# A decoder of two layers on 8 cores: the last phase moved into self-attention's pipeline

## The diff under test

phase_self and phase_last become one phase, phase_self_last. The steps of the last phase stand among those of self-attention in each engine's order, which a new table AT sets for all engines, and x4 stays in SBUF. The last part has one set of buffers instead of four, laid into room that earlier phases kept, and two PSUM banks (w0, w1); for that the two score tiles shrink from 1024 to 512 columns, one head each, and maxima and exponentials are made head by head. The normalisation (x - mean) * rstd moves from VectorE to ScalarE, as x * rstd + shift, with the shift made on GpSimd. h of the batches after the first is rounded on GpSimd instead of VectorE, and three of the steps that split the keys into bf16 parts move to GpSimd too. The clearing of semaphores between the two phases goes.

```diff
@@ phase_self becomes phase_self_last @@
-def phase_self(nc, K, x2, hs, x4s, kvs):
+def phase_self_last(nc, K, x2, hs, kvs, out, s_out):
...
+        y5, yb = tile(first_room, 0), tile(first_room, 1)
+        ym, yT = tile(cT_room, 0), tile(cT_room, 1)
+        qt = cT_room[:, 2 * TILE:2 * TILE + NT * H * 8].rearrange("p (h e) -> p h e", e=8)
+        qe, qk, qo = [tile(kv_room, n) for n in range(3)]
+        kvc = kv_room[0:V, 3 * TILE:3 * TILE + 2 * D]
...
+        S = [ctx.enter_context(nc.psum_tensor(f"c_s{r}", [P, 512], F32)) for r in range(2)]
+        w0, w1 = [ctx.enter_context(nc.psum_tensor(f"c_w{k}", [P, 512], F32)) for k in range(2)]
...
@@ order: one table of places for all engines @@
+        AT = {"qk": 13174, "mt": [52170, 52291], "v": 15557,
+          "s2": [55670, 56145, 56351, 57978, 60186, 60567, 61973, 62408, 64014, 64653, 65610, 67484, 70100, 71172, 71956, 72976],
+          "st": [21375, 25402, 32138, 35383], "av": [60681, 67395, 72987], "ao": 73471,
+          "s1": [35813, 35818, 37482, 37529, 37885, 39486, 42969, 44609, 45892, 46510, 46859, 46943, 47233, 47801, 50549, 51043],
+          "back": 74209, "oturn": 75600, "down": 4667, "proj": 76099, "turn": 9011, "mr_act": [51647, 53636],
+          "q1": 11994, "k1": 20719,
+          "ex": [53751, 54210, 59559, 59790, 60324, 60923, 61477, 61779, 64259, 64481, 67221, 69872, 71432, 73015, 73128, 73759],
+          "so_act": [22927, 31340, 35585, 35959], "oT": 74308, "hq": 308, "oxT": 75769, "xT": 11108,
+          "qb": 12794, "kb": 17647, "mr_dve": [51796, 52856], "vs": 20195, "qa": [18367, 19062], "h": 11900,
+          "so_dve": [24271, 25822, 38454, 38940],
+          "mx": [39141, 39163, 39318, 39409, 39570, 40189, 40587, 42631, 46956, 47999, 48867, 49149, 49426, 49434, 49480, 49961],
+          "o": 77455, "x3": 3853, "x4": 77944, "xn": 4952, "mparts": 50922, "qparts": 59344, "rstd": 44059,
+          "xb": 59376, "kmag": [2524, 11028], "kout": 2650, "kln": 11731, "kpow": 11866, "kmax": 13960,
+          "kexp": 15217, "kkeys": 25151, "ksort": [26792, 38924, 38935, 38960, 50676], "kchosen": 51740,
+          "kfocus": 52135, "stats0": 78664, "xm": 79264, "KV": 90301, "qmag": 87945, "qmax": 90213,
+          "qkeys": 90694, "qsort": 97157, "qchosen": 97511, "qfocus": 100207, "z": 108864, "rz": 114753,
+          "y": 114757, "x5": 114938, "stats1": 115912, "yn": 113028, "x6": 118074,
+          "yturn": [83920, 100515, 106918, 114179], "xq": 84908, "kv": 88317, "yp": 102695, "xp": 110028,
+          "xM": 118696, "yT": [81475, 100232, 109072, 115196], "qout": 81697, "qln": 88498, "qpow": 89981,
+          "qexp": 91983, "yrstd": [120238, 144200], "yb": 153676, "ldh": 395062, "ldx": 438203,
+          "stkeys": 480485, "ldkeys": 482790, "store": 525890, "h0": 958, "ka": [25999, 26028],
+          "krest": 60183}
+        PERIOD = 38477
+
+        def schedule(steps):
+            order = sorted((at + PERIOD * u, at, u) for at in steps for u in range(OWN))
+            for _, at, u in order:
+                steps[at](u)
...
@@ SyncE @@
+            def load_keys(u):
+                if u == 0:
+                    sp.wait_ge(s_kvs, 32)
+                else:
+                    sp.wait_ge(s_kv, u)
+                sp.dma_start(kvc, kvs[u * V:(u + 1) * V, :]).then_inc(s_kvc, 16)
+
+            def store(u):
+                sp.wait_ge(s_x6, u + 1)
+                sp.dma_start(rows(out, u), yb).then_inc(s_out[u % CH], 16)
...
@@ GpSimd @@
-                pool.wait_ge(s_ve[p], i + 1)
-                pool.tensor_tensor(rstd[p][:, :], rstd[p][:, :], half[:, :], ALU.pow).then_inc(s_rs[p], 1)
+                pool.wait_ge(s_ve[p], 2 * i + 1)
+                pool.tensor_tensor(rstd[p][:, :], rstd[p][:, :], half[:, :], ALU.pow).then_inc(s_ve[p], 1)
+                pool.wait_ge(s_ve[p], 2 * i + 2)
+                for t in range(NT):
+                    pool.tensor_scalar(shift[p][:, t:t + 1], mv[p][:, t, 0:1], rstd[p][:, t:t + 1], -1.0,
+                                       ALU.mult, ALU.mult).then_inc(s_rs[p], 1)
...
+            def rounded_h(u):
+                p, i = u % 2, u // 2
+                if u == 0:
+                    return
+                if u == 1:
+                    pool.wait_ge(s_h2[0], 1)
+                pool.wait_ge(s_h[p], 16 * (i + p))
+                pool.tensor_scalar(h[p][:, :, :], h[p][:, :, :], g[:, 2:3], QMAX, ALU.mult,
+                                   ALU.min).then_inc(s_h1[p], 1)
+                pool.wait_ge(s_h1[p], i + 1)
+                pool.tensor_scalar(h[p][:, :, :], h[p][:, :, :], -QMAX - 1.0, MAGIC, ALU.max,
+                                   ALU.add).then_inc(s_h2[p], 1)
+
+            def k_rest(p, i):
+
+                kh = kf[p][:, :, :].rearrange("p t (h e) -> p (t h) e", h=H)
+                slot = [Ks[p][:, :, :, n * HD:(n + 1) * HD].rearrange("p t h e -> p (t h) e") for n in range(3)]
+                pool.wait_ge(s_k1[p], i + 1)
+                pool.tensor_tensor(kh, kh, slot[0], ALU.subtract).then_inc(s_kr[p], 1)
+                pool.wait_ge(s_kr[p], 2 * i + 1)
+                pool.tensor_tensor(slot[1], kh, zero[:, :].unsqueeze(2).to_broadcast([P, NT * H, HD]),
+                                   ALU.add).then_inc(s_kr[p], 1)
+                pool.wait_ge(s_kr[p], 2 * i + 2)
+                pool.tensor_tensor(slot[2], kh, slot[1], ALU.subtract).then_inc(s_k3[p], 1)
...
@@ ScalarE @@
+            def exponentials(p, i, hh):
+                n, r = (2 * i + p) * STEPS + hh // 2, hh % 2
+                act.wait_ge(s_s2[r], n + 1)
+                if n >= NE:
+                    act.wait_ge(s_av[n % NE], n // NE)
+                elif n < 2:
+                    act.wait_ge(s_kf, KEYS_DONE)
+                act.activation(E[n % NE][:, r, :, :], S[r][:, :], ACT.Exp).then_inc(s_ex[r], 1)
...
+            def normed(p, i):
+                act.wait_ge(s_rs[p], 2 * i + 2)
+                for t in range(NT):
+                    act.activation(xn[p][:, t, :], x3[p][:, t, :], ACT.Identity, bias=shift[p][:, t:t + 1],
+                                   scale=rstd[p][:, t:t + 1]).then_inc(s_xn[p], 1)
...
@@ VectorE @@
-            def normed(p, i):
-                for t in range(NT):
-                    dve.wait_ge(s_rs[p], i + 1)
-                    dve.tensor_scalar(xn[p][:, t, :], x3[p][:, t, :], mv[p][:, t, 0:1], rstd[p][:, t:t + 1],
-                                      ALU.subtract, ALU.mult).then_inc(s_xn[p], 1)
...
-            def k_parts(p, i):
-
-                kh = kf[p][:, :, :].rearrange("p t (h e) -> p (t h) e", h=H)
-                sl = slots(Ks[p])
+            def k_again_first(p, i):
                 dve.wait_ge(s_k1[p], i + 1)
-                dve.tensor_tensor(kh, kh, sl[:, :, 0, :], ALU.subtract).then_inc(s_kr[p], 1)
                 again(p, Ks[p], slice(3, 6, 2), 0, s_kk)
-                dve.wait_ge(s_kr[p], 2 * i + 1)
-                dve.tensor_copy(sl[:, :, 1, :], kh).then_inc(s_kr[p], 1)
+
+            def k_again_second(p, i):
                 dve.wait_ge(s_kr[p], 2 * i + 2)
-                dve.tensor_tensor(sl[:, :, 2, :], kh, sl[:, :, 1, :], ALU.subtract).then_inc(s_kk[p], 1)
                 again(p, Ks[p], slice(4, 5), 1, s_kk)
...
+            def maxima(p, i, hh):
+                n, r = (2 * i + p) * STEPS + hh // 2, hh % 2
+                dve.wait_ge(s_s1[r], n + 1)
+                dve.tensor_reduce(mr[p][:, :, hh:hh + 1].rearrange("p t h -> p h t"),
+                                  S[r][:, :].rearrange("p (h t s) -> p h t s", h=1, t=NT),
+                                  axis=AX_X, op=ALU.max, negate=True).then_inc(s_mx[r], 1)
...
+            def last_result(u):
+                dve.wait_ge(s_ypr, 2 * u + 2)
+                dve.wait_ge(s_yb, u + 1)
+                dve.tensor_tensor(yb, w1[:, :].rearrange("p (t d) -> p t d", t=NT), yb, ALU.add).then_inc(s_x6, 1)
...
@@ TensorE @@
+            def scores(p, i, hh):
+
+                n, r = (2 * i + p) * STEPS + hh // 2, hh % 2
+                if hh == 0:
+                    pe.wait_ge(s_qe0[p], 4 * i + 4)
+                    pe.wait_ge(s_qe1[p], 4 * i + 4)
+                if hh >= 2:
+                    pe.wait_ge(s_mx[r], n)
+                elif n >= STEPS:
+                    pe.wait_ge(s_ex[r], n)
+                for t in range(NT):
+                    last = pe.matmul(S[r][:, t * T:(t + 1) * T], QS[p][:, hh, t * P:(t + 1) * P], KS[p][:, hh, :],
+                                     start=True, stop=True)
...
+
+            def turn_in(u):
+                pe.wait_ge(s_ym, 4 * u + 2)
+                if u:
+                    pe.wait_ge(s_yT, TURNS4 * u)
+                else:
+                    pe.wait_ge(s_kvo, KT - FIRST_KV)
+                y_turn(ym)
+
+            def query_product(u):
+                pe.wait_ge(s_yT, TURNS4 * u + 1)
+                if u:
+                    pe.wait_ge(s_x6, u)
+                y_project(K.Xq).then_inc(s_xq, 1)
...
@@ the caller @@
```

(153 more changed lines are left out.)

540 lines of the change are left out of this document (150 added, 390 removed), and 9 rows, old and new, of the table AT.

## The computation

```python
    x = x + _L0_attn_ref(_layernorm(x, axis=-1), L0_attn_Wq, ...)
    x = x + _L0_xattn_ref(_layernorm(x, axis=-1), ctx_1024)
    x = x + _L0_ffn_ref(_layernorm(x, axis=-1), L0_ffn_clip_x, ...)
    x = x + _L1_attn_ref(_layernorm(x, axis=-1), L1_attn_Wq, ...)
    x = x + _L1_xattn_ref(_layernorm(x, axis=-1), ctx_1024, ctx_1024, ...)
    x = x + _L1_ffn_ref(_layernorm(x, axis=-1), L1_ffn_w_freq_real, ...)

    # _L0_ffn_ref, its end
        h = _act_fake_quant(jax.nn.silu(gate) * up, clip_down[0])
        return jnp.einsum('bsi,hi->bsh', h, _weight_fake_quant(w_down))

    # _L1_attn_ref: 16 heads of 16
        scores = jnp.einsum('bhse,bhte->bhst', q, k) * scale
        attn = jax.nn.softmax(scores, axis=-1)
        out = jnp.einsum('bhst,bhte->bhse', attn, v)
        return out @ Wp.T + bp

    # _L1_xattn_ref: linear attention over 77 context rows
        q = _focus(q, focusing_factor)      # leaky |x|, log, power, softmax, times the mean
        k = _focus(k, focusing_factor)
        qh = _topk_sparsify(qh)             # the 11 largest of each head's 16
        kh = _topk_sparsify(kh)
        z_inv = jnp.einsum('bnd,bd->bn', qh, k_mean) + EPS
        kv = jnp.einsum('bnc,bnd->bcd', kh / sqrt_l, vh / sqrt_l)
        y = jnp.einsum('bnc,bcd->bnd', qh, kv) / z_inv[..., None]
        return y @ Wp.T

    # _L1_ffn_ref: a filter in the frequency domain; the kernel has it as one 256 x 256 matrix M
```

## Baseline

| | |
|---|---|
| median of 3 runs | 1729.44 us (1726.88 to 1740.67) |
| the profiled execution, its own time | 1725.67 us |
| its span, slowest core | 1723.9 us (cores: 1718.5 to 1723.9 us) |
| TensorE busy | 1540.3 us, 89% |
| VectorE busy | 1220.2 us, 71% |
| ScalarE busy | 949.1 us, 55% |
| GpSimd busy | 802.4 us, 47% |
| mean granted TensorE clock | 0.953 to 0.958 over the cores |

### Its profile

The page is one execution under the profiler, slowest core; times in us unless marked ns, Lnnn a source line. Parts: engine busy times, 40 slices in busy tenths (PEclk is TensorE's granted clock), DMA queues, the critical chain, the costliest instruction groups (busy, mean ns, idle before and its releaser), DMA issues. The chain is left out here.

```text
span 1723.9 us, 31512 instructions; the slowest of 8 cores (1718.5 to 1723.9 us)
## 1 busy us (share of the span) xinstructions
PE 1540.3 (89%) x10024; PEld 1195.0 (69%) x10024; DVE 1220.2 (71%) x3426; ACT 949.1 (55%) x2442; POOL 802.4 (47%) x1677
## 2 busy tenths in 40 slices
PE   6699999999999999999999969999967878886686
PEld 5588888888888888888888854444445656664575
DVE  4366777777777767676666456999967887773696
ACT  2355556565555556565555538889943544553342
POOL 3556465565656465565646325798621111210122
PEclk9899999999999999999999979999977998998698
DMA  5335343423323232323322127322210031000110
GB/s 144 83 105 144 108 128 93 116 76 90 98 74 101 85 101 80 106 77 86 101 74 76 51 90 203 97 82 74 61 49 25 7 91 56 7 19 13 37 49 31
DMA packets 223390, 137.52 MB, mean 80 GB/s; under 512 B 76162, under 2 KB 220714, under 8 KB 223226
## 3 DMA queue, kind: packets, MB, share of 16 engines
q1 hardware_dynamic: 221562, 134.66, 27.5%
q10 hardware_dynamic: 1664, 0.86, 0.2%
HBM read 93.85 MB, written 41.63 MB: 79 GB/s over the span
## 5 line engine op out<-in xcount | busy, mean ns | idle before, releaser
L1023 PE MATMUL a_f<-a_xT,a_Wqgv 128*128 128x256 f32 x768 | 178.9, 383 | 0.1
L465 POOL TENSOR_TENSOR a_rstd<-a_mv,a_lneps 128x4 f32<-128x4 f32 x96 | 19.3, 201 | 311.0 <-DVE a_mv L766 310.3
L1023 PEld LDWEIGHTS a_f<-a_xT,a_Wqgv 128*128 128x128 f32 x768 | 141.1, 190 | 23.0 <-issue 6.3
L758 DVE BATCH_NORM_STATS2 a_stats<-a_x 128x6 f32<-128x256 f32 x384 | 134.1, 411 | 8.5 <-DMA a_x<-in_x 8.5
L504 POOL TENSOR_TENSOR a_Xb<-a_Xb,a_outer 32x14 f32<-32x14 f32 (+6 forms) x448 | 114.2, 255 | 35.1
L500 POOL TENSOR_TENSOR a_outer<-a_Xb,a_Gb 32x14 f32<-32x14 f32 (+6 forms) x448 | 112.2, 251 | 35.3
L1503 PE MATMUL b_g<-b_xT,k_wg 128*128 128x512 bf16 (+1 forms) x384 | 115.8, 383 | 14.0 <-DVE b_h L1456 13.1
L1456 DVE SCALAR_TENSOR_TENSOR b_h<-b_u,b_su,b_si 128x512 f32<-128x512 f32 (+1 forms) x128 | 92.8, 740 | 32.5 <-ACT b_si L1406 20.4
L1443 DVE TENSOR_REDUCE b_parts<-b_h 128x1 f32<-128x1024 f32 x96 | 115.7, 1207 | 0.0
L1503 PE MATMUL b_u<-b_xT,k_wu 128*128 128x512 bf16 (+1 forms) x384 | 115.1, 381 | 0.0
L706 ACT COPY a_x1T<-a_g 128x512 f32<-128x512 f32 x64 | 37.5, 586 | 125.8 <-PE a_g L1169 125.8
(11 more groups left out here) (370 smaller groups left out, 4300.9 us busy)
## 6 DMA issues: line engine op xcount, KB each, us to landing
a_x<-in_x SPq DMA_DIRECT2D x64, 256.0 KB, 3.9
a_xT<-in_xT SPq DMA_DIRECT2D x64, 256.0 KB, 4.3
xn_scratch<-a_xno SPq DMA_DIRECT2D x64, 256.0 KB, 2.2
b_x<-xn_scratch SPq DMA_DIRECT2D x21, 512.0 KB, 4.0
a_U_rows<-a_U SPq DMA_DIRECT2D x64, 128.0 KB, 1.8
a_N<-a_N_rows SPq DMA_DIRECT2D x32, 256.0 KB, 2.8
a_M<-a_M_rows SPq DMA_DIRECT2D x32, 256.0 KB, 3.3
h_scratch<-b_h SPq DMA_DIRECT2D x8, 768.0 KB, 6.9
```

What stands on the lines that cost most here:

```text
L758: dve.bn_stats(stats[n][p][:, t, :], x[s][:, t, :]).then_inc(s_st[n], 1)
L1023: last = pe.matmul(bank[:, at:at + T], Wqgv[:, m, k, :], xT[s][:, k, :], start=k == 0, stop=k == ND - 1)
```

## On the chip

The edit cost 2.4% of the run time.

The change made the kernel slower: 1778.92 us, the median of 4 runs (1772.91 to 1892.99), against 1735.06 us for the kernel before, the median of its 4 runs, one more than above. The ratio is 1.0245, with a 95% interval from 1.0168 to 1.0322. In some executions one half of the chip ran at a lower granted clock and took longer; the ratios leave these out, one of the four here (without it the median is 1774.6 us) and three of the four of the kernel with smaller score tiles further down.

The account below looks back on a forecast made before the run. TensorE was taken to bound the merged phase: 7 x 42 us of batches + 81 us fill + 43 us tail = 418 us against 465, so 1729 - 47 = 1682 us, stated as 1685 us, between 1660 and 1716.

Parts of the forecast that it names:

- TensorE sets the period, 41 us at best; I take 42: Merged phase: TensorE's work of about 31 + 9.6 us a batch sets the period, taken as 42 us with waits.
- TensorE's work: Merged phase: self-attention's about 31 us plus the last part's 9.6 us at full clock, about 41 us a batch.
- Halved maxima add little: Self-attention's maxima on VectorE, made head by head: 1.22 us per 1024 elements before, halving them adds little.
- GpSimd's rounding: Rounding of h in self-attention: VectorE is spared 1.01 + 0.96 us a batch, GpSimd stays under 25 us.
- The rival named in the forecast: Single-buffered last chain and halved score banks together set a 49 us period, kernel 1732 us; within 1% 0.11, slower 0.06.
- Granted clock: Merged phase: the granted clock should stay near full, as busy TensorE keeps it in self-attention before the change.
- The tail: End of the kernel: the last batch's chain adds some 43 us, in place of the last phase's 127 us.
- The forecast's own base: Self-attention before the change: 36.7 us a batch, 338 us in all, leaving 81 us for one batch as fill.

## Looking back

### Why the prediction was wrong

The changed kernel took 1778.9 us, where 1685 us was forecast, with 1660 to 1716 us as the range; it is 2.45% slower than before. The main cause is that the period of the merged pipeline is 53.7 us a batch, from one x4 (the end of self-attention) to the next, because TensorE stands still for some 12 us of every batch. The forecast had 42 us; before the change it was 34.8 us by this measure. Seven times 18.9 us are 132 us lost; the shorter tail gave back 88 us and the head lost 3.

**The step that failed: "TensorE sets the period, 41 us at best; I take 42".** The 41 us were TensorE's work of both phases added up, and one microsecond more was allowed for waiting; the steps of the one phase were to fill the gaps of the other. The work was right, the waiting was not. On core 0 from 1350 to 1550 us TensorE is busy 77% of the time in the changed kernel, 40.6 us of a batch of 52.7 us, at a granted clock of 0.90. The other 12.1 us are waits. The runs take the longer batch apart like this. The table is of core 4; the cores differ by up to 1.5 us a batch with their granted clocks. The terms are taken in this order, and another order could size them otherwise.

| kernel | first and last x4, us | a batch, us | added |
|---|---|---|---|
| before the change | 1346.0, 1586.0 | 34.3 | |
| before, with score tiles of one head only | 1349.4, 1622.6 | 39.0 | +4.7 |
| changed, without the last part, h rounded on VectorE | 1343.2, 1622.0 | 39.8 | +0.8 |
| the same with the last part in it | 1345.8, 1697.0 | 50.2 | +10.4 |
| the changed kernel (h rounded on GpSimd) | 1350.9, 1722.4 | 53.1 | +2.9 |

The +0.8 us hold all else that the change did to self-attention: the new order, the normalisation on ScalarE, the key parts on GpSimd. The largest term is the last part itself: 10.4 us. The forecast priced its TensorE work at 9.6 us a batch and let about half of it vanish in idle time. It did not vanish. In kernel time, the merged last part adds 1751.9 - 1635.9 = 116 us to a kernel without it; as a phase of its own it had 127 us. So merging by itself gained some 11 us, where 47 us were expected of the whole change. The smaller score tiles cost 34 us when put alone into the kernel before, and the rounding on GpSimd 23 us in the changed one. With h on VectorE and two steps of the order moved, the merged kernel took 1734.3 us, ratio 1.0007: as much as before, not less. On core 0, from 1350 to 1550 us, the kernel without the last part and the one with it, both with h on VectorE:

```profile
1350.00:1550.00 200.00, 158.52 (x1417) 106.93 (x1415) 122.16 (x240) 100.82 (x155) 46.59 (x55) 0.94 0.11 34
```
```profile
1350.00:1550.00 200.00, 158.68 (x1332) 118.83 (x1330) 146.34 (x451) 106.71 (x180) 56.39 (x80) 0.95 0.12 37
```

TensorE is busy 79% of the time in both: 31.2 us of a batch of 39.4 us, then 40.0 us of 50.4 us. The last part's work did fill gaps, and its own steps opened as many. Without it TensorE waited 23.1 us of these 200 us for the maxima; with it these are 4.0 us, and the last part's transposes (L2407) and products (L2415) wait 20.6 us for what ScalarE and VectorE have to make first:

```profile
PE c_w L2407 <- ACT k_cT L1937: 8.8, 7, 1.8
PE c_w L2407 <- DVE k_kv L2191: 7.1, 4, 2.1
...
PE c_s L2331 <- DVE c_mr L2069: 4.0, 9, 0.9
PE c_w L2407 <- DVE k_kv L2216: 2.9, 3, 1.2
...
PE c_w L2415 <- ACT k_cT L1906: 1.8, 4, 0.5
```

Each engine takes its steps in a fixed order, and the step at the head waits while steps behind it are ready. Moving just two steps out of such places, with no work changed, took 2.5 us off a batch and brought the kernel to 1758.0 us. What each of the other waits costs, and what more buffers or another order would give, was not tried.

**"Halved maxima add little" failed.** With nothing but the smaller score tiles the kernel before took 1762 us (one execution, no interval) against 1728 us. The forecast counted instruction time, 1.2 us of VectorE a batch. But with tiles of one head TensorE and VectorE hand over twice as often, and each tile covers half as much work: TensorE's waits for the maxima grew from 5.0 to 19.9 us in 200 us. They are four times as many (40 instead of 10), and the longest went from 0.5 to 1.6 us. The kernel without the last part has the same wait (23.1 us). In the merged kernel it is down to 4.0 us, so the 4.7 us a batch are the price in self-attention by itself; what two-head tiles would give back in the merged kernel was not run.

**GpSimd's rounding was priced by GpSimd's own time only.** The forecast held that GpSimd stays under 25 us a batch, which is about right (busy 95.9 us in 200 us, 25.3 us a batch), and took 2 us off VectorE. The two roundings take 5.46 + 5.38 us on GpSimd, 1.01 + 0.96 us on VectorE, and during them some VectorE steps stand still: a cast of 128 x 32 took 4.93 us instead of 0.25, ending 0.09 us after the rounding. TensorE's waits for the steps behind that cast are 14.0 us in 200 us, 3.7 us a batch. With h rounded on VectorE again the cast took 0.25 us in every batch, these waits were gone, and the kernel took 1751.9 us against 1774.6 us. The granted clock rose with it, from 0.90 to 0.95, but TensorE's busy time a batch went only from 40.6 to 40.0 us. The Trainium skill says on the page "SBUF — State Buffer", section "Who interferes with whom", that VectorE's second pair of SBUF ports is also GpSimd's only one and that whoever issues first has it for the whole instruction; that casts and copies on VectorE can take it, that an operation with two SBUF inputs contends with a GpSimd instruction that reads SBUF, and that reductions never do. The trace agrees in which steps are held and not in how long: the held steps were that cast, in the kernel without the last part a difference of two SBUF tiles (4.10 us instead of 0.21), and a two-input step of the last part (up to 4.29 us instead of 0.42), while five reductions from PSUM took 3.12 us beside a rounding, as usual. But only the cast was held to the rounding's end; the two-input steps went on 1.0 to 1.2 us before it.

**The rival named in the forecast, 1732 us at a period of 49 us, came nearer, but was still 47 us short, and for partly the wrong reason.** It put the single-buffered last part first: the next query product waits for the result before. With the last filter left out that loop was 11 to 17 us shorter, and a batch only 2.4 us (the kernel 1750.2 us). In the changed kernel too the result was ready 2.4 us before the next query product started. The loop doesn't set the period. Its other half, the smaller score tiles, was real for self-attention by itself. The 1734 us of the merged kernel with two steps moved and h on VectorE are the time of another kernel, not of the one that this rival spoke of.

**Granted clock.** The forecast said that it stays near full. It was 0.90 on core 0 from 1350 to 1550 us (0.96 before) and 0.75 on core 2 from 1450 to 1550 us:

```profile
1350.00:1550.00 200.00, 154.00 (x1193) 116.02 (x1196) 150.28 (x423) 96.46 (x164) 95.92 (x82) 0.90 0.12 38
```
```profile
1450.00:1550.00 100.00, 82.20 (x552) 61.58 (x549) 73.09 (x176) 44.09 (x74) 46.51 (x41) 0.75 0.10 34
```

That missed, but it is not the main term: core 2 ended with a span of 1771.0 us and core 0 with 1767.6 us, and core 0 has 52.7 us a batch too. With h on VectorE the clock was 0.95 on core 0, and a batch there still 50.4 us.

**What was right, and what only cancelled.** The tail was right: 43 us forecast from the last x4 to the end, 41.5 us measured, in place of 130 us. TensorE's work was right too (41 us). The forecast's own base was not: it read 36.7 us a batch from one rounding of h to the next, where x4 follows x4 in 34.8 us, and so left 81 us for the head, but the first x4 starts 90 us after the phase does before the change, and 93 us in the changed kernel. In the kernel before, the two errors nearly cancel (81 + 7 x 36.7 = 338 us, 90 + 7 x 34.8 = 334 us). In the changed one, the batches missed by 7 x 11.7 = 82 us and the head by 12 us, together nearly the whole miss.

### What to carry to other kernels

Busy shares of two phases can be added for a bound, not for a time: before merging, ask of each step at the head of an in-order queue what it waits for. Here the second phase filled 19 us of waits in 200 us and brought 21 us of its own, so its work came on top in full. Count what must shrink to make room: halving a buffer that two engines hand to and fro can cost waits at every hand-over, here 4.7 us a batch against 1.2 us of instruction time, in a pipeline that has nothing else to put in them. Before moving work from VectorE to GpSimd, look for casts, copies and two-input SBUF steps of VectorE at that time; one long GpSimd instruction can hold a 0.25 us step for 5 us.

### What the runs showed of the hardware

GpSimd took 5.46 us for a multiply-and-minimum over 1536 fp32 elements a partition, 3.6 ns an element, where VectorE took 1.01 us for the same: a factor of 5.4. The two-step form is not what makes it dear, for a multiply-and-add over 1024 elements, in an earlier phase of the kernel before, took 1.12 us, 1.1 ns an element:

```profile
L1338 POOL TENSOR_SCALAR b_xq<-b_x,b_g x21: 1115/1120/1130, 1032.4 to 1237.6; 128x1024 f32<-128x1024 f32 x21
```

The second rounding (maximum, then add) took 5.38 us for 1536. Both dear ones hold a minimum or a maximum; that this is the reason was not tried alone. A sum of two tiles of 512 elements took GpSimd 1.27 us, 2.5 ns an element.

How long VectorE is held differs by step. On core 2 of the changed kernel, the casts of line 2080 that began beside a rounding ended 0.09 to 0.10 us after it. The two-input steps of line 2163, which otherwise take 0.42 us, ended 1.03 us before the rounding did, and more of them then ran at their usual pace in what was left of it:

```profile
L2163 DVE SCALAR_TENSOR_TENSOR k_kv<-k_kv x16: 411/418/4286, 1364.3 to 1737.3; 128x256 f32<-128x256 f32 x16
```

A low granted clock does not cost the same everywhere. In the changed kernel core 2 had 0.75 from 1450 to 1550 us, core 0 had 0.90, and the first ended 3.4 us behind. In the kernel without the last part and with h on VectorE core 2 had 0.76 from 1350 to 1450 us, core 4 had 0.93, and the first ended 12.3 us behind (1637.6 and 1625.3 us).
